# Loading two scalar gates on SyncE's queue in mid-stream instead of on ScalarE's queue at the start

### What does this kernel compute?

```python
def _L0_xattn_ref(hidden_states, memory_tokens, memory_mask):
    scores = jnp.einsum('bsd,bmd->bsm', hidden_states, memory_tokens) * scale
    scores = jnp.where(memory_mask[:, None, :], scores, neg_inf)
    attn = jax.nn.softmax(scores, axis=-1)
    readout = jnp.einsum('bsm,bmd->bsd', attn, memory_tokens)
...
x = x + jnp.tanh(g_xattn[0]) * _L0_xattn_ref(_layernorm(x, axis=-1), ctx_2048, mask_BxS2_bk0)
x = x + jnp.tanh(g_ffn[0]) * _L0_ffn_ref(_layernorm(x, axis=-1), L0_ffn_w_gating, L0_ffn_w_linear)
```

### What was edited?

The two transfers leave the head of ScalarE's program. SyncE issues them, one after the other, as a new step `g` behind `c1:0`, the first context load of the second batch, and ahead of `x3`, the load of the last four tiles of x. The semaphore and the step that waits on it are the same.

```diff
     SP_ORDER = steps("""
-        x0 c0:0 x1 c0:2 c0:3 c0:1 m0 m1 x2 c1:0 x3 c1:2 c1:1 w0 c1:3 b2 w1 c2:0 m3 c2:1 w2 m2 b3 c2:3 w3 c2:2
+        x0 c0:0 x1 c0:2 c0:3 c0:1 m0 m1 x2 c1:0 g x3 c1:2 c1:1 w0 c1:3 b2 w1 c2:0 m3 c2:1 w2 m2 b3 c2:3 w3 c2:2
...
+            def load_gates():
+                for i, g in enumerate((g_xattn, g_ffn)):
+                    sp_eng.dma_start(graw[:, i:i + 1], g.rearrange("(a b) -> a b", a=1).broadcast_to([P, 1])).then_inc(g_in, 16)
...
+                elif s[0] == "g":
+                    load_gates()
...
-            actor.dma_start(graw[:, 0:1], g_xattn.rearrange("(a b) -> a b", a=1).broadcast_to([P, 1])).then_inc(g_in, 16)
-            actor.dma_start(graw[:, 1:2], g_ffn.rearrange("(a b) -> a b", a=1).broadcast_to([P, 1])).then_inc(g_in, 16)
             for s in ACT_ORDER:
```

### What does the profiler show before the change?

One profiled execution on the slowest core, in us unless ns is written; L12 is line 12 of the kernel. 1 busy time (PEld: TensorE's weight loads), 2 busy tenths in 40 slices (PEclk: granted clock), 3 DMA queues, 4 the chain that ended last, 5 costly groups with the idle time before them and its releaser, 6 DMA issues.

```text
span 128.2 us, 2510 instructions
## 1 busy us (share of the span) xinstructions
PE 120.1 (94%) x846; PEld 102.8 (80%) x846; DVE 93.0 (72%) x209; ACT 90.6 (71%) x142; POOL 86.9 (68%) x68
## 2 busy tenths in 40 slices
PE   6849999999999999999999999999999899999990
PEld 4548879889987998988999899899897794445880
DVE  1275889898999968795699973594682947778651
ACT  4289997999399999617799793298938539867000
POOL 3249740999768999999993999998399805910000
PEclk9999999999999999999999999999999999999999
DMA  3699989699990799269500140036000000000036
GB/s 44 178 378 288 390 291 194 100 156 175 356 355 26 126 167 173 43 191 305 166 0 5 33 154 0 5 118 212 0 0 0 8 0 0 0 0 0 0 126 206
DMA packets 33924, 15.93 MB, mean 124 GB/s; under 512 B 25716, under 2 KB 32632, under 8 KB 33912
## 3 DMA queue, kind: packets, MB, share of 16 engines
q1 hardware_dynamic: 33624, 15.77, 46.4%
q10 hardware_dynamic: 288, 0.00, 0.1%
HBM read 14.72 MB, written 1.05 MB: 123 GB/s over the span
## 4 chain that ended last, share of the span: by engine, by line
PE 62%; DVE 14%; DMA 9%; POOL 6%; ACT 4%; issue 2%; SPq 0%; DVEq 0%; ACTq 0%
PE pv L751 16%; DMA cn<-in_ctx_dram 9%; PE pv L755 8%; PE scores L775 7%; PE ring L720 7%; PE ring L791 5%; PE scores L733 5%; PE scores L737 5%; PE scores L738 5%; POOL chl_a L416 4%; DVE pT_lo L595 3%; DVE cr L603 3%; DVE wg L641 2%; POOL chl_b L416 2%; ACT chl_a L489 2%
## 5 line engine op out<-in xcount | busy, mean ns | idle before, releaser
L595 DVE TENSOR_TENSOR pT_lo<-ring,pT_hi 128x512 fp32r<-128x512 f32 (+1 forms) x32 | 18.2, 582 | 8.6 <-ACT pT_hi L474 8.6
L474 ACT ACTIVATE pT_hi<-ring 128x512 fp32r<-128x512 f32 (+1 forms) x32 | 15.5, 506 | 11.1 <-PE ring L720 7.5
L416 POOL TENSOR_TENSOR chl_a<-cn,chl_a 128x1024 fp32r<-128x1024 f32 x8 | 19.2, 2399 | 5.7 <-ACT chl_a L489 5.7
L751 PE MATMUL pv<-chl_a,pT_hi 128*128 128x256 f32 x128 | 18.5, 287 | 0.5 <-DVE xs L636 0.5
L613 DVE CUSTOM_DVE_ANT_0 sp<-scores,bias 128x1024 f32<-128x1024 f32 (+1 forms) x16 | 15.7, 984 | 2.9 <-PE scores L738 1.8
L751 PEld LDWEIGHTS pv<-chl_a,pT_hi 128*128 128x128 f32 x128 | 16.4, 189 | 1.0 <-DVE xs L636 0.8
L416 POOL TENSOR_TENSOR chl_b<-cn,chl_b 128x1024 fp32r<-128x1024 f32 (+1 forms) x8 | 13.1, 1641 | 5.1 <-ACT chl_b L489 4.7
L720 PE MATMUL ring<-ident,sp 128*128 128x128 f32 (+1 forms) x104 | 15.7, 273 | 0.8 <-DVE pT_lo L595 0.8
L509 ACT ACTIVATE sp<-sp,nb,sc 128x1601 f32<-128x1601 f32 x8 | 13.8, 1726 | 1.6 <-DVE nb L620 1.6
L430 POOL TENSOR_TENSOR ws<-ws,wg 128x1024 f32<-128x1024 f32 x6 | 14.3, 2388 | 0.6 <-DVE wg L641 0.6
L431 POOL TENSOR_TENSOR wq<-ws,wg 128x1024 bf16<-128x1024 f32 x6 | 14.3, 2387 | 0.5
(11 more groups left out here) (78 smaller groups left out, 273.5 us busy)
## 6 DMA issues: line engine op xcount, KB each, us to landing
cn<-in_ctx_dram SPq DMA_DIRECT2D x12, 512.0 KB, 5.4
cb<-in_ctx_dram SPq DMA_DIRECT2D x16, 192.0 KB, 3.9
ws<-in_L_ffn_w_gating_dram SPq DMA_DIRECT2D x4, 512.0 KB, 4.7
ws<-in_L_ffn_w_linear_dram SPq DMA_DIRECT2D x2, 512.0 KB, 3.8
out_dram<-xs SPq DMA_DIRECT2D x8, 128.0 KB, 2.1
mrow<-in_mask_BxS_bk_dram SPq DMA_DIRECT2D x4, 200.1 KB, 6.4
xs<-in_x_dram SPq DMA_DIRECT2D x1, 512.0 KB, 5.3
cn<-in_ctx_dram SPq DMA_DIRECT2D x4, 65.0 KB
```

The source lines that it names most:

```text
L416: nc.gpsimd.tensor_tensor(chl(b, g)[0:parts, :, D:2 * D], cn[0:parts, t0:t1, :], chl(b, g)[0:parts, :, 0:D].bitcast(f32), ALU.subtract).th ...
L474: nc.scalar.activation(dst, bank_view(f, size), ACT.Copy, scale=-FOLD if f[0] == "X" else 1.0).then_inc(hi_ready, 1)
L595: nc.vector.tensor_tensor(dst, bank_view(f, size), hi.bitcast(f32), ALU.subtract).then_inc(freed, 1)
L751: nc.tensor.matmul(pv[:, 0:D], pT_hi[0:parts, t, :], ctx[0:parts, t - t0, D * part:D * (part + 1)], start=(t == 0 and part == 0), stop=False)
```

### How long did it take before?

| | before |
|---|---|
| time, median of 3 runs | 131.54 us (130.41 to 132.01) |
| span of the profiled execution | 128.2 us |
| busy: TensorE, VectorE, ScalarE, GpSimd | 120.1, 93.0, 90.6, 86.9 us |
| clock granted to TensorE | full in all 40 slices |
| issue to landing, first and second gate | 3.6 and 6.1 us |
| issue to landing, x load of 512 KB (`x3`) | 5.3 us |

### What was expected?

The prediction took the first 30 us as bound by the context's arrival, not the gates; its terms, -0.13 + 0.13, meant no change. It forecast 131.4 us, 130.3 to 132.2 us in 8 cases of 10.

### Faster or slower?

Run time went down by 1.4%.

The kernel with the moved gates takes 128.46 us (median of 5 runs, 127.78 to 130.21) against 130.73 us (129.10 to 132.01) before: a ratio of 0.986 with a 95% interval of 0.982 to 0.990.

What follows compares the result with a forecast made beforehand.

Steps and rivals of the forecast that it cites:

- ScalarE's later table load: Start of kernel: without two issues ScalarE starts its table load sooner, but then waits for x's first statistics; off the path.
- The forecast rival: 4-byte packets in the bulk loads' queue land the `cn` at 15.18 us 2.5 us later: 134.0 us; slower by over 2%: 0.04.
- The sum's +0.13 us: Second `cn` transfer on the chain, at 15.18 us: the moved gates' packets may cost it 0.13 us.
- 0.86 us as forecast: SyncE's queue: the two added gate issues take some 0.86 us, moving the x load from 10.82 to about 11.7 us.
- slack as read from the trace: x arrives near 17.0 us, its statistics run at 18.58 us; gates arrive near 17.4 us, eight before the tanh.
- the 1.6 us forecast: Slack of the moved x load: arrival near 17.0 us, its statistics at 18.58 us after other VectorE work.

### Why was the prediction wrong?

**The step that failed is the price of the gates' packets at the start.** The prediction took the time that these packets occupied the DMA engines (0.1% of 16 engines over 128.2 us, about 2 us in all) and divided it by 16: 0.13 us. Measured, two loads with 256 packets at the start cost 1.6 us against the same loads with two packets. Before the change the first x tile was used 1.35 us later than after it (4.19 us against 2.84 us), and the first context group was complete 1.19 us later (6.88 against 5.69 us). While the packets were in flight the engines moved 93 and 90 GB/s from 2 to 4 us, against 163 and 312 without them: the packets themselves are short, but the engines get little else done. The sum of packet durations is occupancy and not the hold that a train of tiny packets puts on a queue. A smaller part of the miss is the starting point: the median of the kernel before was 131.54 us over the three runs that the forecast started from, and 130.73 us over five, which is 0.8 of the 2.9 us between the forecast of 131.4 us and the measured 128.46 us.

**The main cause of the gain is that these 256 packets left the rush of first loads.** With two extra loads of one packet each at the same place on ScalarE's queue the changed kernel took 128.67 us; with the same two loads at 128 packets each it took 130.26 us, as much as the kernel before (130.37 us measured beside it). So the use of a second queue, the two issues and ScalarE's later table load are not the cause; that last point the prediction had right. How the hold at the start becomes 1.6 us in the time is shown only in part, by the points that follow.

**Why 1.2 us of earlier context gave only 0.25 us at the next step.** After the change TensorE's 22 warm-up matmuls end at 5.91 us, behind the landing of the context, and the transposes of x wait for them; ScalarE copies these before it takes up the context (6.76 us). GpSimd's first split then starts at 7.79 us, before the change at 8.04 us. This lead lasts unchanged to 21.27 against 21.51 us, and then becomes 0.69 us at one step, VectorE's first difference of attention weights (22.41 against 23.10 us). Before the change fifteen of 16 DMA engines had brought their part of a context group of the second batch by 19.16 us, but the last at 21.50 us; ScalarE waited for it, with the copy that VectorE needs next behind it in its list. After the change the group was complete at 20.40 us. The lead of 0.7 us lasts to the end of the attention. In these two traces the late part is thus the larger share of the lead. They are single executions; the medians differ by more.

**What the prediction left out: TensorE's clock.** It had no term for it; the profile of before showed it as full. In the kernel with 256 extra packets at the start TensorE was busy for 0.01, 0.82 and 0.28 us of the three microseconds from 6 to 9 us and was then granted 0.50 (1.2 GHz) until after 12 us; VectorE's first difference of attention weights came 1.64 us later than with two packets, where the first split of the context had come 0.63 us later, so that 1.0 us was lost between the two steps. The Trainium skill, page "TensorE: Matmul & The Clock Gate", section "Part 1: The HAM clock gate", says that "the default state is throttled, and activity releases the throttle". This trace agrees, with 0.50 after a stretch in which TensorE mostly waited, while the trace of the kernel before kept the full clock after much the same stretch (busy 0.08, 1.00 and 0.01 us). The kernel before had a mean clock of 0.99 or less in 13 of 49 executions, and the four kernels without 256 packets at the start in 1 of 33. When TensorE's early gaps in the kernel before were filled with dummy matmuls, the drop was gone, but the time fell only from 130.02 to 129.74 us, within the uncertainty. So in the kernel before the clock is the smaller part of the loss; in the kernel with 256 extra packets it goes with the larger part (129.06 and 129.18 us in the two executions at 0.999 or more, 130.25 to 130.51 us in the other four).

**The forecast rival half happened.** It was that the gates, inside the bulk queue, would hold up the second batch's context by 2.5 us. They do hold the queue: from 13 to 15 us it moved 25 and 3 GB/s, against 399 and 405 in a kernel that loads no gates. The first fifteen parts of the context group on the chain came by 20.35 us, against 19.16 us before, and x landed at 17.78 us, against 16.07 us before. But x is used only at 18.33 us, and the last part of the context group came earlier than before (20.40 against 21.50 us), which the prediction had no reason to expect. The sum's +0.13 us there was wrong too. Without any gate load the kernel takes 128.79 us, so at their new place the gates cost nothing that the medians show. The lag of the last engines stands in all four traces without gates in mid-stream, 21.2 to 21.8 us, and in none of the four with them. The kernel that loads none has it (21.30 us) and is within 0.3 us of the changed one in the median (128.46 us), so the lag does not explain the gain of the medians; but in each trace that has it ScalarE waits for it, and its cause was not found.

**What stays open.** Three one-element loads ahead of all else on SyncE, without 256 packets at the start, took 129.72 us, where the kernel before took 130.02 us beside it. In the traced execution, the fastest, the first context group landed only 0.4 us later than in the changed kernel and the later steps stood where they stood there. Where the median loses its 1.0 us against the kernel with two packets is not shown, except for 0.3 us outside the profiled span.

By that rule, if its packets are those that the profile counts, packets of some 7 ns (an estimate: 2 us over 288) would put the x packets off by little more than their own time; the trace shows 1.35 us. The measurement decides, and since the gates held up SyncE's queue just as well when they were in it, the hold does not need a second queue.

**What was right.** The two issues took 0.43 us each on SyncE, 0.86 us as forecast, and did not delay the next context load (12.54 us, released by GpSimd). x and the tanh of the gates (24.63 us) had slack as read from the trace, though x kept only 0.55 us of the 1.6 us forecast, and the time moved by less than 2%.

### What carries over to other kernels?

Keep loads that spread a few bytes over all partitions out of the first rush, where the first bulk loads set the start: price them by the bandwidth that the neighbouring loads lose while they are in flight, not by the sum of their packets' durations. Move them to a stretch where what queues behind has slack, and check that slack by when it is used. When TensorE waits for first loads, look at the granted clock over several executions; here one profile at full clock did not show the drop that a quarter of the executions had. When an engine with a fixed list waits for a load, look for the last part of that load to land, and for what stands behind it in the list.

### What did the runs show of the hardware that was not expected?

- 256 packets of 4 bytes held up the 16 DMA engines for one to two microseconds at both places where they stood: 1.35 us on the first x tile at the start, and two microseconds at 25 and 3 GB/s in mid-stream. Two loads of one packet each at the start held up nothing (first x tile used at 2.86 us).
- The granted clock fell to 0.50 from 9 us until after 12 us in one traced execution (TensorE busy for 0.01, 0.82 and 0.28 us of the three from 6 to 9 us), while another with nearly the same waits (0.08, 1.00 and 0.01 us) kept the full clock.
- The last of 16 engines brought its part of one 512 KB load 2.3 us after the other fifteen (21.50 against 19.16 us). Such a lag recurred in all four traces without the gates' packets in mid-stream and in none of the four with them, and no run here shows why.
- The issue of one store was held for 1.99 us in one execution, where the others take 0.45 us. Here, at the end of the kernel, the hold went into the span in full: it ended 105.99 us after VectorE's first difference of attention weights, where six other traces have 104.4 to 104.5 us.
